# The beta sum moves from VectorE to GpSimd, and GpSimd folds the selected tokens before VectorE sums them

**Profiler page.** The page is one execution under the profiler, slowest core; times in us unless marked ns, Lnnn a source line. Parts: engine busy times, 40 slices in busy tenths (PEclk is TensorE's granted clock), DMA queues, the critical chain, the costliest instruction groups (busy, mean ns, idle before and its releaser), DMA issues.

```text
span 627.8 us, 6043 instructions
## 1 busy us (share of the span) xinstructions
PE 409.3 (65%) x1878; PEld 184.1 (29%) x1878; DVE 490.9 (78%) x690; ACT 315.3 (50%) x606; POOL 344.9 (55%) x284
## 2 busy tenths in 40 slices
PE   0000054857969696958687979585979999996300
PEld 0000011322423242523233434132434455443200
DVE  3799999998999875997988769979885385124686
ACT  2663554446635675436536745363476433346204
POOL 2658788667666662643656727445574341244237
PEclk9999998777989897988989889789999999998555
DMA  7400001100005010000000100000003000000004
GB/s 260 169 17 17 18 33 26 59 17 0 18 0 219 17 67 1 18 1 17 18 0 17 68 2 17 0 18 1 1 1 137 1 1 2 1 28 7 1 1 103
DMA packets 12786, 21.91 MB, mean 35 GB/s; under 512 B 2961, under 2 KB 3153, under 8 KB 12753
## 3 DMA queue, kind: packets, MB, share of 16 engines
q1 hardware_dynamic: 11312, 21.48, 9.6%
q0 software_dynamic: 1440, 0.04, 0.7%
HBM read 17.28 MB, written 4.24 MB: 34 GB/s over the span
## 4 chain that ended last, share of the span: by engine, by line
DVE 44%; PE 25%; issue 16%; ACT 7%; POOL 5%; DMA 2%; SPq 1%; POOLq 0%; DVEq 0%; ACTq 0%
DVE F L1002 10%; DVE G L1009 9%; PE ps L801 6%; PE ps L802 5%; PE ps L803 5%; DVE ps L1026 3%; POOL out L532 2%; DVE F L1018 2%; PE ps L914 2%; PE ps L916 2%; PE ps L915 2%; DVE Tg L1236 2%; DVE xs L1179 2%; DMA xTb<-in_xT 2%; DVE ps L1054 2%
## 5 line engine op out<-in xcount | busy, mean ns | idle before, releaser
L801 PE MATMUL ps<-base_hi,wg_hi 128*128 128x512 f16 x352 | 145.1, 412 | 84.4 <-DVE Tg L1232 64.1
L802 PE MATMUL ps<-base_lo,wg_hi 128*128 128x512 f16 x352 | 144.3, 410 | 0.0
L803 PE MATMUL ps<-base_hi,wg_lo 128*128 128x512 f16 x352 | 143.4, 407 | 0.0
L511 POOL TENSOR_TENSOR h_lo<-Tg,h_hi 128x512 f16<-128x512 f32 x44 | 52.9, 1203 | 141.6 <-ACT h_hi L747 141.6
L1009 DVE TENSOR_TENSOR_SCAN G<-ps,F 128x512 f32<-128x512 f32 x64 | 78.9, 1274 | 1.1
L914 PE MATMUL ps<-wd_hi,h_hi 128*128 128x512 f16 x176 | 68.8, 391 | 14.1 <-DVE xf L1148 12.6
L801 PEld LDWEIGHTS ps<-base_hi,wg_hi 128*128 128x128 f16 x352 | 36.4, 103 | 135.9 <-DVE Tg L1232 70.8
L916 PE MATMUL ps<-wd_hi,h_lo 128*128 128x512 f16 x176 | 68.8, 391 | 0.0
L915 PE MATMUL ps<-wd_lo,h_hi 128*128 128x512 bf16 x176 | 68.6, 390 | 0.0
L747 ACT ACTIVATE h_hi<-Tg 128x512 f16<-128x512 f32 x44 | 27.6, 627 | 60.5 <-DVE Tg L1236 60.5
L417 POOL TENSOR_TENSOR EU<-G,F 128x512 f32<-128x512 f32 x32 | 40.5, 1267 | 22.2 <-ACT F L580 22.2
(11 more groups left out here) (169 smaller groups left out, 860.5 us busy)
## 6 DMA issues: line engine op xcount, KB each, us to landing
kbuf<-in_kT SPq DMA_DIRECT2D x20, 256.0 KB, 3.0
xTb<-in_xT SPq DMA_DIRECT2D x4, 1024.0 KB, 5.9
z<-in_x SPq DMA_DIRECT2D x4, 1024.0 KB, 9.3
out<-z SPq DMA_DIRECT2D x16, 256.0 KB, 2.8
h_lo<-in_gu_pack SPq DMA_DIRECT2D x1, 704.0 KB, 6.6
xf<-in_gu_scale SPq DMA_DIRECT2D x1, 704.0 KB, 7.8
z<-in_dn_pack SPq DMA_DIRECT2D x1, 640.0 KB, 12.1
h_hi<-in_dn_scale SPq DMA_DIRECT2D x1, 640.0 KB, 12.7
```

The source lines that it names most:

```text
L511: g.tensor_tensor(h_lo[:, j, :], Tg[:, j % 2, :], h_hi[:, j, :], ALU.subtract).then_inc(s["hidden_low"], 1)
L801: nc.tensor.matmul(dst, wg_hi[:, m, cols], base_hi[:, m, :], start=(m == 0), stop=False)
L802: nc.tensor.matmul(dst, wg_hi[:, m, cols], base_lo[:, m, :], start=False, stop=False)
L803: return nc.tensor.matmul(dst, wg_lo[:, m, cols], base_hi[:, m, :], start=False, stop=(m == CT - 1))
```

**Old kernel.**

| part | value |
|---|---|
| span of the profiled execution | 627.8 us |
| time of that execution | 629.58 us |
| TensorE (PE) busy | 409.3 us (65%) |
| VectorE (DVE) busy | 490.9 us (78%) |
| ScalarE (ACT) busy | 315.3 us (50%) |
| GpSimd (POOL) busy | 344.9 us (55%) |
| chain that ended last | DVE 44%, PE 25%, issue 16%, ACT 7%, POOL 5% |

**Task.**

```python
def _forward(x, ln_gamma, ln_beta, spline_bases, spline_slopes, output_scale):
    mu = jnp.mean(x, axis=-1, keepdims=True)
    var = jnp.mean(jnp.square(x - mu), axis=-1, keepdims=True)
    xn = (x - mu) * jax.lax.rsqrt(var + LN_EPS) * ln_gamma + ln_beta
    xf = xn.reshape(N, D)                       # 2048 tokens x 512 channels
    ...
    input_sigs = jnp.sign(xf)
    tile_scores = input_sigs @ tile_sigs.T      # 64 tiles of 8 channels
    ...
    tile_idx = jnp.argmax(jnp.where(in_cluster, tile_scores, -jnp.inf), axis=-1)
    tok_dims = DIMS[tile_idx]
    x_slice = jnp.take_along_axis(xf, tok_dims, axis=1)   # the chosen 8 channels
    tok_min = x_slice.min(axis=1)
    tok_max = x_slice.max(axis=1)
    ...
    return x + out.reshape(B, S, D)
```

**Change tried.** GpSimd adds beta right behind its gamma product, ahead of its part of the mixing and of the residual sum, and VectorE's beta sum is gone. For the first three batches GpSimd also adds, behind the selection, the upper 32 tiles (channels 256 to 511) onto the lower 32, and VectorE sums over 32 tiles instead of 64. The last batch keeps the sum over 64.

```diff
@@ rows, on GpSimd @@
                 if second:
                     g.wait_ge(s["normalised"], t)
                     g.tensor_tensor(xf[:, c1, :], xf[:, c1, :], gam[:, :], ALU.mult).then_inc(s["gamma_applied"], 1)
+                    g.wait_ge(s["gamma_applied"], t)
+                    g.tensor_tensor(xf[:, c1, :], xf[:, c1, :], bet[:, :], ALU.add).then_inc(s["beta_applied"], 1)
                 if weigh is not None:
                     seeded(weigh)
@@ select_slice, on GpSimd @@
                                 .broadcast_to([P, n * TILES, SLICE]), ALU.mult).then_inc(s["slice_selected"], 1)
+                if n == TC:
+                    g.wait_ge(s["slice_selected"], b + 1)
+                    g.tensor_tensor(xf[:, :, 0:C // 2], xf[:, :, 0:C // 2], xf[:, :, C // 2:C], ALU.add).then_inc(s["halves_added"], 1)
@@ rows, on VectorE @@
-                if third:
-                    v.wait_ge(s["gamma_applied"], t - 1)
-                    nc.vector.tensor_tensor(xf[:, c2, :], xf[:, c2, :], bet[:, :], ALU.add).then_inc(s["beta_applied"], 1)
                 if start:
                     start()
@@ gather, on VectorE @@
-                v.wait_ge(s["slice_selected"], b + 1)
-                nc.vector.tensor_reduce(xb, xf[:, :, :].rearrange("p c (t j) -> p c j t", j=SLICE),
+                v.wait_ge(s["slice_selected"] if lo < TC else s["halves_added"], b + 1)
+                nc.vector.tensor_reduce(xb, xf[:, :, 0:C if lo < TC else C // 2].rearrange("p c (t j) -> p c j t", j=SLICE),
                                         axis=AX, op=ALU.add).then_inc(s["slice_ready"], 1)
```

More of the change, by code:

```diff
@@ L203, in build_program @@
                  "beta_applied signs_ready signs_turned signs_copied tile_scores_ready chain_step range_step "
-                 "tile_chosen slice_selected slice_ready ranges_updated chosen_turned chosen_copied "
+                 "tile_chosen slice_selected halves_added slice_ready ranges_updated chosen_turned chosen_copied "
                  "tables_looked_up tables_copied ranges_turned ranges_reduced range_looked_up offset_ready "
```

**Predicted.** It took the row stages to be bound by a path alternating between GpSimd, with little slack, and VectorE. Terms 0.45 + 1.6 + 1.6 + 0.6 - 0.9 = +3.3 us, less a little, gave 632.6 us, range 629.8 to 635.2 us.

**After the run.** The edit hardly moved the run time (+0.34%).

The changed kernel takes 631.80 us (median of 15 runs, 630.69 to 634.11); the kernel before, run beside it, 630.61 us (15 runs, 626.42 to 632.65). The ratio on record is 1.0034, with a 95% interval of 1.0019 to 1.0050: slower by about 2.1 us.

A forecast was written before the change was run, and what follows sets the result against it.

The forecast's parts named there:

- The sum that leaves VectorE gives back nothing: Row stages: removing VectorE's 0.69 us beta sum only lengthens its 0.49 us wait for GpSimd's small power.
- The size of the moved sum on GpSimd: Beta sum on GpSimd, in front of the residual sum: about the gamma product's time, 1.27 us.
- The row stages: End of the first three batches: GpSimd has little slack, so moved betas cost 0.45, 1.6 and 1.6 us.
- the two parts forecast: Second batch: some 0.75 us reach VectorE; at the last row 1.27 us precede ekv, which had 0.28 us idle.
- the same for the third: Third batch's row stage: the same loss as the second batch's, 1.6 us.
- The first batch: First batch's row stage: only 0.45 us lost, since its beta sum met contention before (longest 1.75 us).
- The last batch and the tail: Last row stage bound by TensorE; its last gamma, beta and sign run serially, 1.27 for 0.69 us: +0.6 us.
- The fold: Halved VectorE sum saves 1.9 us, waits about 1.4 us: 0.4 to 0.5 us off in two batches, none in third.
- The total: Whole kernel: terms sum to +3.3 us, less a little; 632.6 us predicted, chance of slower 0.67.
- the "little": Whole kernel: an unsized amount taken off the +3.3 us for waits that absorb a part.

**Why the prediction was right, and which terms were off.**

**The main cause.** The change makes the kernel slower because three of the four beta sums of a batch now run on GpSimd inside the row stage (the FFN output and norm of four blocks of 128 tokens at the end of a batch). There they stand in front of the residual sum, of the small power (0.55 us by itself) that releases VectorE's next sum over the FFN output, and, at the end of the stage, of the product ekv that VectorE's scan waits for. With the betas of these three blocks moved and nothing else the kernel took 633.15 us against 629.57 us (ratio 1.0049, 1.0030 to 1.0068). With only the fourth block's beta moved the ratio was 0.9999 (0.9978 to 1.0021), and with only the fold 0.9999 (0.9978 to 1.0019). The whole change measured 1.0034 (1.0019 to 1.0050). How much of these losses goes through TensorE's clock is open, see below.

**"The sum that leaves VectorE gives back nothing": right for VectorE's own time in the row stages, wrong in step 0 and for ScalarE.** With beta left out of the kernel on every engine, VectorE was busy 8.2 us less (490.9 to 482.7) and the kernel took 628.21 us against 629.52 us (ratio 0.9988, interval 0.9968 to 1.0008). In the second batch's row stage its wait for GpSimd's small power grew from 0.49 to 1.53 us instead. But the beta of block 2 stood on VectorE in step 0 of the next batch, between two instructions without idle time: there the changed kernel gets 0.60 us back in each of the second and third batch (its lag behind the kernel before falls from 2.56 to 1.96 and from 2.00 to 1.40 us). In the third batch 0.25 us of it were lost again to a wait for TensorE one instruction later. And in the row stages ScalarE no longer waits for VectorE's beta ahead of its sign (0.35 and 0.20 us in the second batch), so that VectorE's waits for ScalarE's tanh fall from 1.02 and 0.97 us to 0.67 us. The prediction had neither term.

**The size of the moved sum on GpSimd: right.** It was put at the gamma product's 1.27 us and took 1.27 us, against 0.69 us on VectorE. The Trainium skill, "GPSIMD Engine Reference", § Engine selection, has elementwise operations with two inputs at about twice VectorE's time on GpSimd; the trace agrees, with 1.27 / 0.69 = 1.84.

**The row stages: right in the mechanism and nearly in the total, off in the parts.** Forecast were 0.45, 1.6 and 1.6 us for the first three batches; the traces have 1.05, 1.27 and 1.00 us, 3.32 us together where 3.65 us were forecast. In the second batch the small power at the last block brings 0.94 us and the product ekv 0.91 us, about the two parts forecast, and ScalarE's earlier tanh takes 0.65 us back. In the third batch no product ekv stands behind the last beta, so the forecast "the same for the third" had a term too many; its small power brought 1.20 us.

The first batch was put low because its longest beta sum on VectorE had taken 1.75 us in contention with GpSimd, and that was taken to vanish. It did not vanish, it moved: in the first batch GpSimd's own beta takes 1.78 us beside VectorE's difference base_lo, and in the second batch base_lo takes 1.76 us instead of 0.68 us, beside GpSimd's residual sum (354.38 to 355.64 us). The Trainium skill, "SBUF — State Buffer", § Who interferes with whom, says that a VectorE instruction with two inputs in SBUF contends with a GpSimd instruction that reads SBUF, and that VectorE's reduce does not contend. The trace agrees with both: the reduce over 1,024 columns took 2.02 us in each of three batches, in the first two of them beside two subtractions on GpSimd.

The 1.05 us of the first batch are not GpSimd's order alone. Its second small power was released last by ScalarE, which had waited for TensorE's FFN output (timelines of ScalarE and GpSimd of the changed kernel):

```profile
231.52 0.60 ACT L654 ACTIVATE junk<-ps 128x512 bf16<-128x512 f32 x1 [1.56 <-PE ps L921]
...
232.52 0.55 POOL L476 TENSOR_TENSOR stat<-stat,half 128x1 f32<-128x1 f32 x1 [0.42 <-ACT stat L656]
```

Between 220 and 226 us TensorE's granted clock was 0.53 there, 1.00 in the kernel before. The kernel with only the fourth block's beta moved had 0.56 there and lost 0.97 us in this stage with no moved beta in it. With the beta alone moved and the clock at 1.00 there, the stage lost 1.54 us. So the moved sums cost time in this stage without the clock, but in the trace of the changed kernel the two can't be told apart. In the third batch the same wait is 0.25 us.

**The second moved sum as a test of the slack.** With beta added twice on GpSimd the kernel took 643.32 us: the first sum cost about 4 us, the second 9.9 us. VectorE's wait for the small power at the last block of the second batch went from 0.49 us (beta on VectorE) to 0.96 us (one sum on GpSimd) to 3.41 us (two). The first sum was partly hidden in gaps of 0.2 to 0.3 us on GpSimd, and ScalarE's earlier tanh gave some of it back; that the second found neither left is read from these traces and was not tested by itself.

**The last batch and the tail: right.** Its row stage was taken to be bound by TensorE, and the changed kernel loses nothing there (3.88 us behind at step 0 of that batch, 3.89 us at the last block). The tail was put at +0.6 us and is +0.39 us. In it gamma and beta follow each other on GpSimd, and the sign on ScalarE waits for them (timelines of GpSimd and ScalarE of the changed kernel):

```profile
585.50 1.26 POOL L481 TENSOR_TENSOR xf<-xf,gam 128x512 f32<-128x512 f32 x1 [1.25 <-ACT xf L667]
586.84 1.26 POOL L483 TENSOR_TENSOR xf<-xf,bet 128x512 f32<-128x512 f32 x1
...
588.13 0.63 ACT L661 ACTIVATE sgn<-xf 128x512 bf16<-128x512 f32 x1 [2.23 <-POOL xf L483]
```

From gamma to the sign 2.63 us pass; before, with VectorE's beta between (581.62 to 583.64), it was 2.02 us. The rest of the difference was made good behind it by a mask product of 0.69 us that had taken 0.89 us beside the selection.

**The fold: right in the mechanism, the term too large.** GpSimd's sum of the upper half of the selected tokens onto the lower half was put at -0.9 us in two batches and is -0.25 us. Two sizes were off by a little, and the difference of two nearly equal terms is small: the fold takes 2.43 us (2.2 forecast), and VectorE's sum over half the columns 2.02 us instead of half of 3.86 us. So VectorE waits 1.66 us longer and saves 1.86 us at most. In the fourth batch the sum ends 0.26 us earlier against the kernel before, and 12 us later waits for TensorE and ScalarE have taken that back.

**The total.** Forecast were +2.8 us with a range of 0 to +5.4 us; measured are +2.1 us by the ratio and +1.2 us by the medians. The two profiles differ by 4.3 us at the last sum over the tiles, but 1.51 us of that arise in the setup, before anything that the change touches, and the last section says from what. Less these, 2.8 us are left. That this is the number forecast is luck in part: the fold was put 0.65 us too high and the 1.2 us that step 0 gives back had no term, the row stages and the tail came out 0.5 us below their terms, and the "little" taken off the sum of +3.3 us had no working. Waits for TensorE and ScalarE brought another 1.1 us back in the steps of the second batch and took 1.6 us in those of the third; the two nearly cancel.

**What stays open.** In the steps of the third batch the lag grows by 0.88 us; 1.17 us appear at step 7 alone, where TensorE's granted clock stays low longer. Windows of the kernel before and, below, of the changed kernel, in the same 10 us (length; busy time and count of TensorE, its weight loads, VectorE, ScalarE and GpSimd; then the granted clock, DMA share, GB/s):

```profile
412.00:422.00 10.00, 10.00 (x44) 4.59 (x43) 6.65 (x10) 5.72 (x9) 2.24 (x2) 0.88 0.01 2
```

```profile
412.00:422.00 10.00, 9.82 (x36) 4.80 (x37) 5.48 (x7) 4.03 (x7) 1.78 (x2) 0.68 0.01 2
```

The mean clock is 0.88 of full speed before the change and 0.68 after it, so more of the stretch runs at 1.2 GHz instead of 2.4 GHz. In the 10 us ahead of it, 402 to 412 us, the mean clock was 0.67 in both, with TensorE busy for 5.99 us and 4.33 us. The trace with only the moved beta and that with only the first three blocks moved have the same step (+1.1 us at step 7); those without beta, with the fold alone, with only the fourth block moved and with the doubled sum do not have it. So it goes along with the once-moved sum.

The clocks of all executions point the same way. With the beta alone moved, all 6 had a mean granted clock below 0.889, and with the first three blocks' beta moved 10 of 12, against 3 and 5 of the 23 runs of the kernel before beside them; those of the kernel before took 632.36 and 632.07 us (medians), its others 629.1 and 629.0 us. So a low clock goes with about 3 us by itself, and a large part of the 3 to 4 us of these two kernels may come by this way. Not all of it: of the whole change 10 of 15 executions had 0.889 or more, and their median is 631.69 us, some 2.6 us above such executions of the kernel before, though these were run at another time. How a shift of some 2 us would set the clock of a later stretch is not shown. It is also not settled whether the fold is worth more on top of the moved beta than alone: the medians are 631.80 us with it and 633.39 us without, the intervals of the ratios overlap, and the traces show 0.25 us for it.

**What to carry to other kernels.**

When work is moved from the busiest engine to one with a lower busy share, look at what stands behind it in the receiving engine's order and who waits for that: here GpSimd was 55% busy over the span and had 0.2 to 0.3 us of slack where the sums landed. A small instruction (a power of 128 numbers) behind the moved work carries the delay to the engine that was to be relieved. To split a reduction between two engines pays only if the first half's time is hidden; here a 2.43 us fold for 1.86 us less reduction gained 0.13 us in each of two batches. And before traces of two kernels are set against each other stretch by stretch, compare TensorE's granted clock there.

**What the runs showed of the hardware that was not expected.**

Two profiles of kernels that are alike up to there differ by 1.5 us in the setup. In the trace of the kernel before VectorE's `E<-kbuf` at 21.64 us took 0.42 us; in that of the changed kernel it met a GpSimd instruction that had begun at 21.11 us and took 5.72 us. That instruction began earlier because ScalarE, which feeds it, had got a transfer (xTb<-in_xT) 0.8 us sooner. Timelines of the kernel before (GpSimd, VectorE), then of the changed kernel:

```profile
21.92 5.51 POOL L455 TENSOR_TENSOR xf<-xf,h_hi 128x2816 bf16<-128x2816 f16 x1 [7.42 <-ACT h_hi L550]
...
21.64 0.42 DVE L988 TENSOR_SCALAR E<-kbuf 128x512 f32<-128x512 f32 x1
```

```profile
21.11 5.86 POOL L455 TENSOR_TENSOR xf<-xf,h_hi 128x2816 bf16<-128x2816 f16 x1 [6.70 <-ACT h_hi L555]
...
21.54 5.72 DVE L993 TENSOR_SCALAR E<-kbuf 128x512 f32<-128x512 f32 x1
```

In two of the eight profiles VectorE begins first, by 0.28 and 0.12 us, and has the short instruction; in the six others GpSimd begins first, by 0.07 us or more, and VectorE takes 5.72 us. The two begin step 0 of the first batch 1.7 to 2.1 us before the six. ScalarE's instruction behind the transfer begins at 16.20 and 15.99 us in the two and at 15.92 us or earlier in the six, so the arrival of the transfer goes with which engine is first. A comparison of single traces has to begin behind it.
